# Routed blocks of three sizes (8 of 512, 4 of 256, 3 of 128 slots) in a transformer layer on eight cores

### What does this kernel compute?

```python
scores = sigmoid((xt @ gate_w.T).astype(float32))      # 2048 tokens, 8 experts
top_scores, sel = top_k(scores, 2)
...
routed_x = xt[token_idx] * slot_scores[:, None]
for e in range(8):
    m = (expert_sorted == e)[:, None]
    h = silu(routed_x @ w1[e].T) * (routed_x @ w3[e].T)   # 2048 -> 1024
    out_r = out_r + h @ w2[e].T * m                       # 1024 -> 2048
shared = silu(xt @ sw1.T) * (xt @ sw3.T) @ sw2.T
out = shared.at[token_idx].add(out_r)
```

### Which lines change?

Three of the seven blocks of 256 slots become blocks of 128, those behind the big blocks 0, 2 and 4. The number of blocks stays 19. Each expert's slots now lie in up to three segments (big, mid, low), and the routing hands out mid and low blocks with more VectorE steps. New small buffers (left out in the diff) hold the steps' results. The wait before the final gather counts the stores by NTILE.

```diff
--- before.py
+++ after.py
@@ -30,8 +30,10 @@
 VW = HD + 1
 
 NBIG, BIG = 8, 512
-NSMALL, SMALL = 7, 256
-NSLOT = NBIG * BIG + NSMALL * SMALL
+NMID, MID = 4, 256
+NLOW, LOW = 3, 128
+FIRST_MID, FIRST_LOW = NBIG * BIG, NBIG * BIG + NMID * MID
+NSLOT = FIRST_LOW + NLOW * LOW
 NTILE = NSLOT // 128
 RING = 6
 
@@ -39,10 +41,15 @@
 def block_table():
 
     blocks = [("shared", 0, 4, None)]
+    mid = low = 0
     for i in range(NBIG):
         blocks.append(("routed", i * 4, 4, i))
-        if i < NSMALL:
-            blocks.append(("routed", NBIG * 4 + i * 2, 2, NBIG + i))
+        if i in (0, 2, 4):
+            blocks.append(("routed", FIRST_LOW // 128 + low, 1, NBIG + NMID + low))
+            low += 1
+        elif i < NBIG - 1:
+            blocks.append(("routed", FIRST_MID // 128 + mid * 2, 2, NBIG + mid))
+            mid += 1
     for q in range(1, 4):
         blocks.append(("shared", 4 * q, 4, None))
     return blocks
@@ -237,7 +244,7 @@
         return t
 
     R.pos = small("pos", 2 * NT, I32)
-    R.widx = small("widx", NBIG + NSMALL, I32)
+    R.widx = small("widx", NBIG + NMID + NLOW, I32)
     R.tabi = small("tabi", NTILE, I32)
     R.tabs = small("tabs", NTILE)
     R.sc2 = small("sc2", 2 * NT)
...
@@ -466,8 +481,8 @@
     for c in range(NT):
         t = CSEQ[c]
         if c == 0:
-            gp.wait_ge(S.out_st[0], 16 * 25)
-            gp.wait_ge(S.out_st[1], 16 * 25)
+            for half in range(2):
+                gp.wait_ge(S.out_st[half], 16 * len(range(half, 4 + NTILE, 2)))
         ge(gp, S.y_st[c % 3], 16 * (c // 3))
         src = R.s_y0 if t < 4 else R.s_xmid
         gp.dma_start(R.base[c % 3][:], src[t * 128:(t + 1) * 128, :]).then_inc(S.base_ld[c % 3], 16)
@@ -744,35 +759,61 @@
     do(ve.tensor_reduce(R.xb[:], cmp3, AX.X, ALU.add))
     do(ve.tensor_single_scalar(R.xb[:], R.xb[:], R.spare[:, 0:1], ALU.is_lt))
     own.mark(ve.tensor_tensor(R.nbig[:], R.full[:], R.xb[:], ALU.add))
-    own.mark(ve.tensor_single_scalar(R.nsml[:], R.rem[:], 0.0, ALU.is_gt))
-    do(ve.tensor_single_scalar(R.cute[:], R.rem[:], float(SMALL), ALU.is_gt))
-    own.mark(ve.tensor_tensor(R.nsml[:], R.nsml[:], R.cute[:], ALU.add))
+    do(ve.tensor_scalar(R.parts[:], R.rem[:], float(BIG // LOW), float(BIG), ALU.mult, ALU.add))
+    do(ve.tensor_tensor(R.cmp[:, 0:32].rearrange("p (e f) -> p e f", f=4),
+                        R.parts[:].unsqueeze(2).broadcast_to([128, 8, 4]), thr, ALU.is_gt))
+    own.mark(ve.tensor_reduce(R.parts[:], R.cmp[:, 0:32].rearrange("p (e f) -> p e f", f=4), AX.X, ALU.add))
     do(ve.tensor_single_scalar(R.xb[:], R.xb[:], 0.0, ALU.is_equal))
-    do(ve.tensor_tensor(R.nsml[:], R.nsml[:], R.xb[:], ALU.mult))
+    do(ve.tensor_tensor(R.parts[:], R.parts[:], R.xb[:], ALU.mult))
+    own.mark(ve.tensor_single_scalar(R.pairs[:], R.parts[:], 2.0, ALU.is_ge))
+    do(ve.tensor_single_scalar(R.room[:], R.parts[:], 4.0, ALU.is_ge))
+    do(ve.tensor_tensor(R.pairs[:], R.pairs[:], R.room[:], ALU.add))
+    do(ve.scalar_tensor_tensor(R.parts[:], R.pairs[:], -2.0, R.parts[:], ALU.mult, ALU.add))
+    take_first(ve, do, R, R.nmid, R.pairs, NMID)
+    do(ve.tensor_tensor(R.pairs[:], R.pairs[:], R.nmid[:], ALU.subtract))
+    do(ve.scalar_tensor_tensor(R.parts[:], R.pairs[:], 2.0, R.parts[:], ALU.mult, ALU.add))
+    take_first(ve, do, R, R.nlow, R.parts, NLOW)
+    do(ve.tensor_tensor(R.parts[:], R.parts[:], R.nlow[:], ALU.subtract))
+    for least in (1.0, 3.0):
+        do(ve.tensor_single_scalar(R.room[:], R.parts[:], least, ALU.is_ge))
+        do(ve.tensor_tensor(R.nmid[:], R.nmid[:], R.room[:], ALU.add))
     own.mark(ve.tensor_tensor_scan(R.ibig[:], rc(RC_ONE, 8), R.nbig[:], 0.0, ALU.mult, ALU.add))
-    do(ve.tensor_tensor_scan(R.isml[:], rc(RC_ONE, 8), R.nsml[:], 0.0, ALU.mult, ALU.add))
+    own.mark(ve.tensor_tensor_scan(R.imid[:], rc(RC_ONE, 8), R.nmid[:], 0.0, ALU.mult, ALU.add))
+    do(ve.tensor_tensor_scan(R.ilow[:], rc(RC_ONE, 8), R.nlow[:], 0.0, ALU.mult, ALU.add))
     wf2 = R.cmp[:, 64:192].rearrange("p (b e) -> p b e", e=8)
-    steps = rc(RC_IDX, 8).unsqueeze(2).broadcast_to([128, 8, 8])
-    own.mark(ve.tensor_tensor(wf2[:, 0:8, :], R.ibig[:].unsqueeze(1).broadcast_to([128, 8, 8]), steps, ALU.is_le))
-    do(ve.tensor_tensor(wf2[:, 8:16, :], R.isml[:].unsqueeze(1).broadcast_to([128, 8, 8]), steps, ALU.is_le))
-    do(ve.tensor_reduce(R.wf[:], wf2, AX.X, ALU.add))
-    do(ve.tensor_scalar(R.wf[:], R.wf[:], 7.0, 128.0, ALU.min, ALU.mult))
-    ve.tensor_scalar(R.widx[:], R.wf[:, 0:NBIG + NSMALL], rc(RC_P, 1), 0.0, ALU.add, ALU.add).then_inc(S.v_widx, 1)
+    lo = 0
+    for n, inc in ((NBIG, R.ibig), (NMID, R.imid), (NLOW, R.ilow)):
+        steps = rc(RC_IDX, n).unsqueeze(2).broadcast_to([128, n, 8])
+        own.mark(ve.tensor_tensor(wf2[:, lo:lo + n, :], inc[:].unsqueeze(1).broadcast_to([128, n, 8]), steps,
+                                  ALU.is_le))
+        lo += n
+    own.wait()
+    do(ve.tensor_reduce(R.wf[:, 0:lo], wf2[:, 0:lo, :], AX.X, ALU.add))
+    do(ve.tensor_scalar(R.wf[:, 0:lo], R.wf[:, 0:lo], 7.0, 128.0, ALU.min, ALU.mult))
+    ve.tensor_scalar(R.widx[:], R.wf[:, 0:NBIG + NMID + NLOW], rc(RC_P, 1), 0.0, ALU.add, ALU.add).then_inc(S.v_widx, 1)
 
     own.mark(ve.tensor_single_scalar(R.cute[:], R.nbig[:], float(BIG), ALU.mult))
     own.mark(ve.tensor_tensor(R.offa[:], R.ibig[:], R.nbig[:], ALU.subtract))
-    do(ve.tensor_tensor(R.offd[:], R.isml[:], R.nsml[:], ALU.subtract))
+    own.mark(ve.tensor_tensor(R.offm[:], R.imid[:], R.nmid[:], ALU.subtract))
+    do(ve.tensor_tensor(R.offl[:], R.ilow[:], R.nlow[:], ALU.subtract))
+    own.mark(ve.scalar_tensor_tensor(R.cutm[:], R.nmid[:], float(MID), R.cute[:], ALU.mult, ALU.add))
     own.mark(ve.tensor_single_scalar(R.offa[:], R.offa[:], float(BIG), ALU.mult))
-    do(ve.tensor_scalar(R.offd[:], R.offd[:], float(SMALL), float(NBIG * BIG), ALU.mult, ALU.add))
-    do(ve.tensor_tensor(R.offd[:], R.offd[:], R.cute[:], ALU.subtract))
-    do(ve.tensor_tensor(R.offd[:], R.offd[:], R.offa[:], ALU.subtract))
+    own.mark(ve.tensor_scalar(R.offm[:], R.offm[:], float(MID), float(FIRST_MID), ALU.mult, ALU.add))
+    do(ve.tensor_scalar(R.offl[:], R.offl[:], float(LOW), float(FIRST_LOW), ALU.mult, ALU.add))
+    own.mark(ve.tensor_tensor(R.offm[:], R.offm[:], R.cute[:], ALU.subtract))
+    do(ve.tensor_tensor(R.offl[:], R.offl[:], R.cutm[:], ALU.subtract))
+    do(ve.tensor_tensor(R.offl[:], R.offl[:], R.offm[:], ALU.subtract))
+    do(ve.tensor_tensor(R.offm[:], R.offm[:], R.offa[:], ALU.subtract))
     per = lambda x: x[:].unsqueeze(1).broadcast_to([128, NT, 8])
     do(ve.tensor_tensor(t3(R.grid), R.pb[7][:, 0:128].rearrange("p (t e) -> p t e", e=8),
                         R.exc[:].rearrange("p (e t) -> p t e", t=NT), ALU.add))
-    do(ve.tensor_tensor(t3(R.gsel), t3(R.grid), per(R.cute), ALU.is_ge))
-    own.mark(ve.tensor_tensor(t3(R.gsel), t3(R.gsel), per(R.offd), ALU.mult))
+    own.mark(ve.tensor_tensor(t3(R.gsel), t3(R.grid), per(R.cute), ALU.is_ge))
+    do(ve.tensor_tensor(t3(R.gsl), t3(R.grid), per(R.cutm), ALU.is_ge))
+    own.mark(ve.tensor_tensor(t3(R.gsel), t3(R.gsel), per(R.offm), ALU.mult))
+    own.mark(ve.tensor_tensor(t3(R.gsl), t3(R.gsl), per(R.offl), ALU.mult))
     do(ve.tensor_tensor(t3(R.grid), t3(R.grid), per(R.offa), ALU.add))
     do(ve.tensor_tensor(R.grid[:], R.grid[:], R.gsel[:], ALU.add))
+    do(ve.tensor_tensor(R.grid[:], R.grid[:], R.gsl[:], ALU.add))
     own.mark(ve.tensor_tensor(R.m1[:], R.m1[:], R.grid[:], ALU.mult))
     do(ve.tensor_tensor(R.m2[:], R.m2[:], R.grid[:], ALU.mult))
     own.mark(ve.tensor_reduce(R.posf[:, 0:NT], t3(R.m1), AX.X, ALU.add))
@@ -794,6 +835,15 @@
         one = ve.tensor_tensor(ohn[:, :, v, :], ohm, R.val[v][:].unsqueeze(2).broadcast_to([128, cols, NTILE]),
                                ALU.mult)
     one.then_inc(S.v_oh, 1)
+
+
+def take_first(ve, do, R, out, want, n):
+
+    do(ve.tensor_tensor_scan(R.room[:], R.rc[:, RC_ONE:RC_ONE + 8], want[:], 0.0, ALU.mult, ALU.add))
+    do(ve.tensor_tensor(R.room[:], R.room[:], want[:], ALU.subtract))
+    do(ve.tensor_scalar(R.room[:], R.room[:], -1.0, float(n), ALU.mult, ALU.add))
+    do(ve.tensor_single_scalar(R.room[:], R.room[:], 0.0, ALU.max))
+    do(ve.tensor_tensor(out[:], R.room[:], want[:], ALU.min))
 
 
 def scale_rows(ve, R, S, i, k):
```

More of the change, by code:

```diff
@@ L260, in declare @@
     R.gsel = small("gsel", 128)
+    R.gsl = small("gsl", 128)
     R.ne = small("ne", 8)
@@ L266, in declare @@
     R.nbig = small("nbig", 8)
-    R.nsml = small("nsml", 8)
+    R.nmid = small("nmid", 8)
+    R.nlow = small("nlow", 8)
+    R.imid = small("imid", 8)
+    R.ilow = small("ilow", 8)
+    R.parts = small("parts", 8)
+    R.pairs = small("pairs", 8)
+    R.room = small("room", 8)
+    R.cutm = small("cutm", 8)
+    R.offm = small("offm", 8)
+    R.offl = small("offl", 8)
     R.ibig = small("ibig", 8)
-    R.isml = small("isml", 8)
     R.cute = small("cute", 8)
     R.offa = small("offa", 8)
-    R.offd = small("offd", 8)
```

### What did one profiled run look like?

The page is one execution under the profiler, slowest core; times in us unless marked ns, Lnnn a source line. Parts: engine busy times, 40 slices in busy tenths (PEclk is TensorE's granted clock), DMA queues, the critical chain, the costliest instruction groups (busy, mean ns, idle before and its releaser), DMA issues.

```text
span 3173.8 us, 50509 instructions; the slowest of 8 cores (3139.6 to 3173.8 us)
## 1 busy us (share of the span) xinstructions
PE 2850.2 (90%) x18191; PEld 1503.7 (47%) x18498; DVE 1384.8 (44%) x2297; ACT 1070.3 (34%) x1535; POOL 308.8 (10%) x281
## 2 busy tenths in 40 slices
PE   2699646999999999998999989999999999999787
PEld 1454212554555555554444446465564655644333
DVE  3545424776777777763455522121121111213344
ACT  3445323666666666665111111111111111100000
POOL 0000000000000000001322101000010000001111
PEclk9899878999999999999999989999999999999898
DMA  8279999999667655631465967696786966867774
GB/s 206 92 86 115 115 115 125 132 113 111 89 94 107 92 85 93 107 54 61 166 198 187 323 221 256 229 343 215 278 268 238 316 239 252 294 259 265 283 247 164
DMA packets 77950, 573.64 MB, mean 181 GB/s; under 512 B 32640, under 2 KB 32912, under 8 KB 45584
## 3 DMA queue, kind: packets, MB, share of 16 engines
q0 software_dynamic: 32352, 422.38, 58.3%
q1 hardware_dynamic: 45360, 148.00, 13.1%
HBM read 601.94 MB, written 213.91 MB: 257 GB/s over the span
## 4 chain that ended last, share of the span: by engine, by line
PE 75%; DVE 8%; issue 6%; DMA 6%; another core or an unknown queue 3%; ACT 2%; DVEq 0%; POOL 0%; ACTq 0%; SPq 0%; POOLq 0%
PE pp L1225 18%; PE pb L1225 9%; PE pp L1139 7%; PE pp L1206 7%; PE pb L1157 7%; PE pb L1182 6%; PE pp L1066 6%; PE pp L1033 5%; PE pp L1037 4%; DVE mx L655 3%; PE pb L1139 3%; DMA xin<-x 1%; DMA r<-s_out,pos 1%; PE pp L1236 1%
## 5 line engine op out<-in xcount | busy, mean ns | idle before, releaser
L655 DVE TENSOR_REDUCE mx<-pb 128x1 f32<-128x512 f32 x1024 | 659.8, 686 | 252.9 <-PE pb L1157 206.0
L873 ACT ACTIVATE et<-pp 128x1024 bf16<-128x1024 f32 x512 | 524.4, 1024 | 293.5 <-PE pp L1037 293.1
L1139 PE MATMUL pp<-w2b,h 128*128 128x512 bf16 x1311 | 305.7, 389 | 43.7 <-DVE base L825 39.3
L1157 PE MATMUL pb<-kt,q 128*128 128x512 bf16 x977 | 312.5, 386 | 31.9 <-DVE mx L655 22.0
L1182 PE MATMUL pb<-vtm,et 128*128 128x129 bf16 x4096 | 326.2, 221 | 11.7 <-issue 6.7
L1206 PE MATMUL pp<-xnt,wsl 128*128 128x512 bf16 x1127 | 258.4, 387 | 85.0 <-DMA wsl<-wqp 83.5
L1182 PEld LDWEIGHTS pb<-vtm,et 128*128 128x128 bf16 x4096 | 277.2, 98 | 94.2 <-issue 20.0
L1225 PE MATMUL pp<-xtb,w1b 128*128 128x512 bf16 (+1 forms) x1614 | 291.6, 339 | 2.3 <-DVE xtb L814 1.4
L1033 PE MATMUL pp<-q,kt 128*128 128x512 bf16 x928 | 285.8, 381 | 7.8 <-DVE mx L655 1.1
L1225 PE MATMUL pp<-xtb,w3b 128*128 128x512 bf16 (+1 forms) x1578 | 284.4, 338 | 1.2
L1139 PEld LDWEIGHTS pp<-w2b,h 128*128 128x128 bf16 x1344 | 133.2, 100 | 207.6 <-issue 59.1
(11 more groups left out here) (197 smaller groups left out, 2453.9 us busy)
## 6 DMA issues: line engine op xcount, KB each, us to landing
s_out<-base SPq DMA_DIRECT2D x46, 1024.0 KB, 10.3
s_w<-w1p POOLq DMA_DIRECT2D x9, 4096.0 KB, 45.4
s_w<-w3p POOLq DMA_DIRECT2D x9, 4096.0 KB, 40.6
s_w<-w2p POOLq DMA_DIRECT2D x9, 4096.0 KB, 35.1
xin<-x SPq DMA_DIRECT2D x16, 1024.0 KB, 6.1
xres<-x SPq DMA_DIRECT2D x16, 1024.0 KB, 8.4
s_xmid<-xres SPq DMA_DIRECT2D x16, 1024.0 KB, 3.9
y<-base SPq DMA_DIRECT2D x16, 1024.0 KB, 8.3
```

What stands on the lines that cost most here:

```text
L655: ve.tensor_reduce(R.mx[n // 16 % 2][:, n % 16:n % 16 + 1], R.pb[4 + n % 2][:, 0:512], AX.X, ALU.max).then_inc(S.v_max, 1)
L873: sc.activation(R.et[u % 2][:, st * 1024:(st + 1) * 1024], R.pp[st % 2][:, :], AF.Exp, scale=1.0 / HD).then_inc(S.a_e, 1)
L1139: mm = te.matmul(R.pb[job % RING][:, 0:512], R.h[:, hc * 512 + j * 128:hc * 512 + (j + 1) * 128], R.w2b[:, hc * D + n * 512:hc * D + (n + ...
L1157: te.matmul(R.pb[4 + n % 2][:, 0:512], R.q[:, u * 512 + qt * 128:u * 512 + (qt + 1) * 128], R.kt[:, g * T + kb * 512:g * T + (kb + 1) * 51 ...
```

### What were the times without the change?

| | |
|---|---|
| time, median of 3 runs (lowest, highest) | 3277.74 us (3174.49, 3290.69) |
| time of the profiled execution | 3175.2 us |
| its span, slowest core (all cores) | 3173.8 us (3139.6 to 3173.8) |
| TensorE matmul busy | 2850.2 us, 90% |
| VectorE busy | 1384.8 us, 44% |
| ScalarE busy | 1070.3 us, 34% |
| chain that ended last, share of TensorE, VectorE, DMA | 75%, 8%, 6% |
| HBM traffic | read 601.94 MB, written 213.91 MB, 257 GB/s |
| stores of routed tiles | 46, 1024 KB each, 10.3 us to landing |

### What was expected?

TensorE was taken to set the pace in the routed stage. 3175.2 - 66 (three tiles) + 30 (waits and lower clock) + 5 (routing) gave about 3145 us, range 3115 to 3265 us.

### Did it help?

Change in run time: -0.72%.

| | before | after |
|---|---|---|
| time, median of 5 runs | 3175.73 us | 3154.74 us |
| ratio of the undisturbed runs, 95% interval | | 0.9928 (0.9908 to 0.9947) |
| spans of the cores in the profiled execution | 3139.6 to 3173.8 us | 3120.9 to 3153.6 us |
| TensorE matmul busy, slowest core | 2850.2 us | 2830.9 us |

The account below looks back on a forecast made before the run.

Parts of the forecast that it names:

- Three tiles are worth 22 us each on TensorE's path, 66 us: Routed blocks: TensorE drops the work of three tiles that held no needed slot, 22 us each, 66 us saved.
- The third product of a low block waits 2 to 3 us for its weights: Block of 128 slots: the third product's load takes 18.6 us, wanted after 17.6 us, so 2 to 3 us of waiting.
- TensorE waits 4 to 6 us for the next block's w1: End of a 128-slot block: the next block's first weights, wanted at 25 us, come late; 4 to 6 us of waiting.
- With some time at a lower clock, 10 us are lost for each low block, 30 in all: Around each 128-slot block: both weight waits plus some lower-clock time after the gaps, 10 us a block, 30 us in all.
- the upper of its two landing times: 128-slot block: 8.4 MB of weights and some 2 MB of stores take 34 us at 308 GB/s.
- The longer routing costs 5 us in block 0: Routing: about 29 more VectorE instructions at 0.27 us, 8 us less 0.5 us; after 2.3 us of slack, 5 us come through.
- nearly full only in the small blocks: Routed stage: the DMA engines were claimed to be nearly full only inside the small blocks, with TensorE setting the pace.
- the 35 forecast: Terms against the kernel: 30 us around the 128-slot blocks and 5 us from the longer routing.
- The rival: 128-slot blocks: three weight loads share the DMA rate, each block waits over 20 us, 3195 us; no chance of its own given.

### Why was the prediction right, and which term was too small?

The kernel went from 3175.73 to 3154.74 us, a ratio of 0.9928 (0.9908 to 0.9947), for a forecast of 3145 us. The main cause of this small outcome is that a low block (one of 128 slots) is shorter than the weight loads that must land in it. Dropping three tiles frees 67.0 us of TensorE's time, and the weight traffic around the three low blocks takes about 38 us of it back: with the weight loads of the low blocks and of the big ones behind them left out, the 15 routed blocks took 929.5 us, with them 967.3 us, before the change 996.5 us. All stages here are means over the eight cores of one profiled execution.

- *Three tiles are worth 22 us each on TensorE's path, 66 us.* Right. With those loads gone, a low block took 24.8 us (the forecast said 25) and the routed blocks were 67.0 us shorter than before. TensorE had worked nearly without a gap in the routed blocks before the change (0 to 8.5 us of gaps in a core), so nothing of this was hidden elsewhere.
- *The third product of a low block waits 2 to 3 us for its weights.* Nearly right: it was 3.1 us on the mean of the 24 low blocks (three in each core), 1.9 to 2.8 us in core 2 and up to 6.6 us in core 0 (in five of the 24 the profile puts it down to VectorE's copy of the turned rows and not to the load). In core 2 this load is issued 0.9 us into the block and lands some 19 us later, against 17.9 us of other work.
- *TensorE waits 4 to 6 us for the next block's w1, the weights of its first product.* Right: 5.4 us on the mean, from 2.2 to 7.8 us.
- *With some time at a lower clock, 10 us are lost for each low block, 30 in all.* Right in kind, too small: 12.5 us for each (low block 35.4 for 24.8, the big one behind it 86.6 for 84.7), 38 us. TensorE was idle for 9.0 of the 12.5 us, the two waits and 0.5 us that the profile puts down to neither. That is the top of the 6 to 9 us of the forecast. It is also what the upper of its two landing times gives: 34 us, less the 25 us that the block's work takes. The other 3.5 us, where the forecast's 10 us left 1 to 4, are matmuls that ran slower. In core 2, 16 of them behind a wait took 5.40 us where 16 take 3.62, and the granted clock of one low block was 0.94. With the loads gone it was 1.00 and nothing was lost.
- *The longer routing costs 5 us in block 0.* Nearly right: TensorE waits 4.7 us for the one-hot table, and the stretch of its w3 product, with the slower matmuls behind that wait, lasts 6.4 us longer. About 3 us come back later in the block, where it waits for DMA anyway, so block 0 is 3.4 us longer. With the new routing and the old blocks it was 3.8 us longer.

The term that was mis-sized is thus the loss around a low block: 9.0 us of waiting for the 7.5 in the middle of the forecast, and 3.5 us of slower matmuls for the 2.5 that this leaves. Behind the waits stands the rate. The forecast set a landing after 34 us, at the 308 GB/s that it read for a small block (the fourteen slices have 304 on the mean), beside one after 24 us, at the rate of the first slices of a big one (432 GB/s on the mean, which it rounded to 400; at 400 it would be 26 us), and took a loss between. It held the DMA engines to be nearly full only in the small blocks, but both stretches are nearly or quite full. From the kernel before, core 2; the last three columns are the granted clock, the busy share of the DMA engines and GB/s:

```profile
2125.00:2141.25 16.25, 16.20 (x76) 7.40 (x76) 2.20 (x3) 2.39 (x4) 0.95 (x1) 1.00 1.03 432
2209.50:2255.00 45.50, 45.08 (x382) 34.74 (x383) 11.55 (x20) 9.17 (x16) 4.74 (x5) 1.00 0.94 304
```

A low block has the loads of the second. Those of core 2 ran at 316, 322 and 334 GB/s with the DMA engines 99 to 100% busy, and in the second of them w1 landed 33.8 us after the block began. Why full DMA engines move 432 GB/s in one stretch and 304 in the other was not tried. The Trainium skill (HBM Reference, "Specifications (TRN2)") gives about 358 GB/s to a core when both cores of a pair stream. The low blocks lie 7 to 12% below that, and the 432 GB/s above it; what the neighbouring core moved in that stretch is not shown. With only the w2 load of each low block left out, which stands ahead of w1 in the queue, the low blocks fell to 26.3 us, the routed blocks to 935.2 us and the kernel to 3118.44 us, within 3 us of the kernel with none of the loads (3115.78 us).

The terms that ran against the kernel are thus 38 + 3 us for the 35 forecast: 67 - 38 - 3 = 26 us less by stages, where the forecast had 31. The medians differ by 21 us. What lies between is outside the terms of the forecast: the mean core began block 0 3.2 us later, and the last three shared blocks were 5.8 us longer in the profiled execution of the changed kernel, most of it in two cores at a lower granted clock (314.0 and 310.9 us at 0.88, the others 297 to 301 us at 0.92 to 0.93). In the kernel before and in the four edited ones the shared blocks took 296.8 to 299.8 us, so this is not put down to the change; its cause was not tried. The stated range, 3115 to 3265 us, would also have held a kernel that had not changed at all, so it is the terms that bear the forecast out, and not the time alone.

The rival, waits of over 20 us in each low block and 3195 us, did not come. Three loads were under way at once, but they landed one after the other and 14 us apart, so the one that is wanted first lands first. With the third of them held back until the second had landed, the low blocks still took 34.4 us for 35.4 (0 to 3 us less by core), while without the first they took 26.3.

### What carries over to other kernels?

When blocks of work shrink but each still reloads its weights, the floor of a block is not its matmuls but the loads that must land within it. Here these are two of 4.2 MB, which at some 320 GB/s, with the stores between them, took 34 us. A block of 256 slots has 45 us of work and hid its loads; one of 128 slots has 25 us and did not. Price such a block at the rate of a stretch that has the same loads and stores, and not at a mean with other stretches: two stretches with full DMA engines moved 432 and 304 GB/s here. Count the loads that stand ahead of the wanted one in the same queue, and beside the waits the slower matmuls behind them (3.5 us for each low block here). Small dependent steps on an engine that another waits for (here 0.27 us each) are to be counted too, with the slack that they have to use up first.

### What did the runs show of the hardware?

- Loads of 4.2 MB issued 7 us apart on one queue landed 14.1 and 14.7 us apart. The second took 25.7 to 27.8 us from its issue in cores 0 to 3. With the one ahead taken away it took 15.0 to 19.0 us in cores 4 to 6; with the one behind held back, 22.8 to 28.0 us in cores 4 to 7.
- Two stretches in which the DMA engines were busy throughout moved 432 and 304 GB/s.
- When the third load was held back, cores 1, 2, 4 and 6, one of each neighbouring pair, had low blocks of 31.4 to 34.5 us, 2 to 3 us less than in the changed kernel. Their neighbours, which came to them 6 to 19 us earlier, had 34.8 to 37.3 us, no less than there. Whether the two share something was not tried.
